# Routing the last row of a sine-attention and mixture-of-experts block as a fifth group, with one load for two sorted tiles

## The chip, the core and the metric

The kernel runs on one core of a Trainium2 chip. The metric is the device time of one launch in microseconds (us). The core has five engines that work through their own instruction lists and meet only at semaphores: PE (TensorE, the matmuls; PEld is its weight load), DVE (VectorE), ACT (ScalarE), POOL (GpSimd) and SP (SyncE, which here only issues DMAs). L731 means line 731 of the kernel before.

## The reference

The input x has 8 rows of 512 tokens with 128 features. Two sublayers follow each other, both behind a layernorm without parameters:

```python
x = x + attention(layernorm(x))   # 16 heads of 8; sin(30 * q.k / sqrt(8)) in place of a softmax
x = x + ffn(layernorm(x))

# ffn, for each token:
expert(x, Wg, Wu, Wd) = silu(x @ Wg.T) * (x @ Wu.T) @ Wd.T          # 128 -> 256 -> 128
probs = sigmoid(x @ Wr.T + rb)                                       # 8 routed experts
out = expert(x, shared weights) + sum over the top 2 e of probs: probs[e] * expert(x, Wg[e], Wu[e], Wd[e])
```

The reference sums over all eight experts with a weight of zero for six of them, so a kernel may compute two experts for each token or all eight.

## The kernel before

**Stages.** The program is written as a sequence of slots (`a` in the code). Each row of the batch has 32 slots for its attention (scores on PE, the sine on ACT, the sum over values on PE), and while row b is in attention, the residual, the second norm, the router and the experts of earlier rows are fitted into the same slots. After 8 x 32 = 256 slots comes the tail (`TAIL`), which has no attention left, only experts. Slot numbers below count from the start of the tail. Every engine's list is written out slot by slot, so an engine that waits holds back all that stands behind it.

**Tiles.** An expert works on a tile of 128 tokens. `gate_up(i)` (L731 to L733) makes 12 matmuls of 128x128: four blocks of hidden columns, each as high weight x high input, high weight x low input, low weight x high input, since every fp32 value is held as two fp16 halves. ACT applies silu (L874), DVE multiplies (`hidden`, L1158), ACT or DVE cuts off the high half (L879, L1165), POOL or DVE makes the low half (`hidden_lo`, L1363 and L1169), and `down(i)` (L746 to L748) makes 6 matmuls, six slots after `gate_up(i)`. Banks and rings are three PSUM banks for each of the two, five `hid`, eight halves.

**Kinds of tile.** A shared tile uses the shared expert. A sparse tile holds 128 rows sorted by expert: routing gives each token two places in a buffer in HBM (`x_sorted`), POOL writes the rows there with indirect DMAs (scatters, L1371), SP loads a tile with a transposing DMA (`load_rows`, L507), and PE takes the weights of the tile's expert at an address held in a register (`piece` adds `bass.ds(place_of[...], P)`; `look_up` fills up to six such registers at a time from a table in SBUF). The result goes to `y_sb` (L1179 on DVE, L886 on ACT), SP stores it (`store_y`, L521), and POOL fetches each token's two results back with indirect DMAs (gathers, L1382), after which `combine` (L1201) adds them, weighted, to the row and SP stores the row (L525). A full tile, of row 7 alone, is a tile of unsorted tokens under one routed expert; DVE adds its result with that expert's weight (L1188), and SP stores each quarter of the row by `store_last` (L529).

**Groups.** Rows are routed in the groups (0,1), (2,3), (4,5) and (6). A group with n token tiles has 2n + 7 sparse tiles at most, and all are computed: 23, 23, 23 and 15. Row 7 is not routed: four shared and 32 full tiles. The plan puts 77 tiles into slots before the tail and 71 into the tail, one in each slot: 31 sparse, 8 shared, 32 full. As long as sparse tiles are there, every third slot of the tail takes a shared or a full tile; slots 46 to 70 hold full tiles alone. Five look-ups stand in the tail, ahead of slots 7, 15, 22, 31 and 40. The last gathers (8, of row 6) stand in slots 57 to 64, beside full tiles.

**Clearing.** `clear` (L511) writes zeros over each `x_sorted` buffer in slots 48 and 50 of the main part, while row 1 is in attention; the keys of row 2 are loaded in slot 52 (`load_keys`, L482), from the same queue, and scores need them from slot 64.

Of the kernel before, what the change touches and what calls it, by code (L numbers as in the profile page):

```python
# [15 lines left out]
P = 128  # L16
# [61 lines left out]
E_TILES = 13  # L78

# [10 lines left out]
ROUTE_GROUPS = [(0, 1), (2, 3), (4, 5), (6,)]  # L90
DENSE = 7
# [4 lines left out]
XT, HR, HB, YR = 5, 5, 8, 6  # L96
# [15 lines left out]
SHARED, SPARSE, FULL = "shared", "sparse", "full"  # L112


def plan():

    shared = [(SLOTS * (j + 1) + S_COPYX2 + 3, (SHARED, j, t, None)) for j in range(ROWS - 1) for t in range(TT)]
    sparse = [(scatter_slot(g, SCATTERS[g]) + 8, (SPARSE, g, i, None)) for g in range(len(ROUTE_GROUPS)) for i in range(GTILES[g])]
# [58 lines left out]

def row_slots():

    out = []  # L180
    for r, i in enumerate(ROUTED_TILES):
        g = TILES[i][1]
        a = scatter_slot(g, SCATTERS[g]) + 1
        if r >= XT:
            a = max(a, GU_SLOT[ROUTED_TILES[r - XT]] + 1)
# [29 lines left out]
def combine_slot(g, row):  # L215
# [4 lines left out]
    return max(last + 8, TAIL + 16) if last + 8 >= TAIL else last + 8  # L220
# [30 lines left out]
BATCH_AT = at([GU_SLOT[TILES.index((SPARSE, g, first, None))] - 1 for g, first, _ in BATCHES])  # L251
# [32 lines left out]
def sine_attention_moe_kernel(nc, x, wq, bq, wk, bk, wv, bv, wo, bo, wgu, wd, wr, rb, ident, out):  # L284
    with ExitStack() as ctx:
# [55 lines left out]
        xt = [sb(f"xt{i}", [P, 2, P], F16) for i in range(XT)]  # L341
# [29 lines left out]
        x_sorted = [dram(f"x_sorted{i}", (MAXT * P, 2 * DM), F16) for i in range(2)]  # L371
        y_sorted = [dram(f"y_sorted{i}", (MAXT * P, DM), F32) for i in range(2)]
# [25 lines left out]
        cleared, scattered, gathered = sem("cleared"), sem("scattered"), sems("gathered", 3)  # L398
# [3 lines left out]
        half_summed, combined, out_stored = sem("half_summed"), sem("combined"), sem("out_stored")  # L402

# [46 lines left out]
        def scattered_by(g):  # L450
            return 16 * (GATHERS_BEFORE[g] + SCATTERS[g])

        @block.sync
        def _(sync):
# [47 lines left out]
            def load_rows(r):  # L502
                _, g, tile, _ = TILES[ROUTED_TILES[r]]
                sync.wait_ge(scattered, scattered_by(g))
                if r >= XT:
                    sync.wait_ge(gu_done, ROUTED_TILES[r - XT] + 1)
                sync.dma_start_transpose(xt[r % XT][:, :, :], x_sorted[g % 2][tile * P:(tile + 1) * P, :]).then_inc(xt_loaded[r % XT], 16)  # L507
# [6 lines left out]
            def store_y(r):  # L514
                i = ROUTED_TILES[r]
                _, g, tile, _ = TILES[i]
                if tile == 0 and g >= 2:
# [3 lines left out]
                sync.dma_start(y_sorted[g % 2][tile * P:(tile + 1) * P, :], y_sb[r % YR][:, :]).then_inc(y_stored[r % YR], 16)  # L521
# [54 lines left out]
        def _(pe):  # L576
# [202 lines left out]
            for a in range(END + 1):  # L779
# [45 lines left out]
                if tail == E_ROUTE:  # L825
                    route(ROWS - 1)
# [639 lines left out]
```

## Time and profile before

| | |
|---|---|
| three runs | 494.1, 496.79, 498.69 us (median 496.79) |
| the profiled execution | 493.97 us |
| its span, first to last instruction | 492.2 us |
| instructions | 13958 |
| tail: from the first `gate_up` of slot 0 to the end | 386.7 to 492.2 us |

The profile is of one execution. Its span is 1.8 us less than that execution's time. A matmul's row in the timeline shows its start and 0.22 us of a pipelined passage, so the spacing of starts tells the pace, not the length of one row.

### The profile page before, as it was taken

What the parts mean: (1) busy time and instruction counts of PE and PEld (TensorE: products, weight loads), DVE (VectorE), ACT (ScalarE), POOL (GpSimd) and SP (SyncE); (2) the same over time, 40 slices, a digit from 0 to 9 for tenths busy, and PEclk for the clock granted to TensorE, in tenths of its full rate; (3) what the DMA queues carried; (4) which work ended last, traced back from release to release, by engine and by line L of the source; (5) the groups of instructions that cost most, each with busy time, mean ns of one, the idle gap of its engine ahead of it and who ended that gap; (6) DMA issues with size and microseconds to landing.
All of it is one profiled execution on the core that took longest, in us unless ns stands there. A gap on an engine that the chain in (4) does not pass through costs nothing.

```text
span 492.2 us, 13958 instructions
## 1 busy us (share of the span) xinstructions
PE 443.7 (90%) x4648; PEld 234.8 (48%) x4648; DVE 289.6 (59%) x1039; ACT 360.8 (73%) x559; POOL 244.4 (50%) x333
## 2 busy tenths in 40 slices
PE   2899899998997969999999999999999898999892
PEld 1322233333322525445454445544544587878892
DVE  6865483352733444748764766574548676346995
ACT  1678989989887848788878876788787455556661
POOL 5452531300474231324888842227888864457661
PEclk9999999999998989999999999999999999999996
DMA  6039569447031663474234944761122422324221
GB/s 165 2 109 247 128 193 336 103 145 178 13 117 45 173 113 99 133 175 80 82 113 117 232 99 130 189 115 60 50 71 71 110 71 62 86 71 108 71 73 33
DMA packets 83763, 56.17 MB, mean 114 GB/s; under 512 B 30320, under 2 KB 78064, under 8 KB 83696
## 3 DMA queue, kind: packets, MB, share of 16 engines
q1 hardware_dynamic: 79392, 47.74, 38.1%
q0 software_dynamic: 3584, 7.35, 5.6%
q8 instruction: 41, 0.67, 0.6%
q10 hardware_dynamic: 720, 0.20, 0.2%
q14 instruction: 26, 0.21, 0.2%
HBM read 22.62 MB, written 27.13 MB: 101 GB/s over the span
## 4 chain that ended last, share of the span: by engine, by line
PE 48%; POOL 16%; DVE 12%; issue 9%; DMA 6%; ACT 4%; SPq 3%; DVEq 0%; ACTq 0%; POOLq 0%
PE o_ps L636 11%; PE score L623 8%; POOL x_sorted L1371 8%; POOL hid_lo L1363 4%; PE g_ps L731 3%; POOL y_back L1382 3%; PE g_ps L733 3%; PE g_ps L732 3%; PE d_ps L746 2%; DMA k_four<-k_minus 2%; DVE x_all L1201 2%; DVE hid L1158 2%; PE score L731 2%; DMA xt<-x_sorted 1%; PE d_ps L748 1%
## 5 line engine op out<-in xcount | busy, mean ns | idle before, releaser
L853 ACT ACTIVATE attn<-score 128x1024 f32<-128x1024 f32 x256 | 256.7, 1027 | 57.5 <-PE score L623 55.7
L1363 POOL TENSOR_TENSOR hid_lo<-hid,hid_hi 128x256 f16<-128x256 f32 x119 | 82.4, 694 | 160.0 <-DVE hid_hi L1165 132.4
L636 PE MATMUL o_ps<-attn,vals 128*32 128x512 f32 x1024 | 138.1, 612 | 0.9 <-ACT o_t L860 0.7
L623 PE MATMUL score<-queries,keys 64*128 64x512 f16 x512 | 98.0, 389 | 4.1 <-ACT attn L853 3.1
L1158 DVE SCALAR_TENSOR_TENSOR hid<-g_ps,gate 128x256 f32<-128x256 f32 x102 | 43.0, 422 | 71.2 <-ACT gate L874 69.7
L623 PEld LDWEIGHTS score<-queries,keys 64*128 64x128 f16 x512 | 24.0, 93 | 121.7 <-issue 77.0
L874 ACT ACTIVATE gate<-g_ps 128x256 f32<-128x256 f32 x102 | 39.2, 384 | 20.9 <-PE g_ps L733 14.7
L731 PE MATMUL g_ps<-xt,w_hi 128*128 128x128 f16 x272 | 50.9, 220 | 3.8 <-DMA xt<-x_sorted 3.7
L732 PE MATMUL g_ps<-xt,w_hi 128*128 128x128 f16 x272 | 50.9, 220 | 0.0
L733 PE MATMUL g_ps<-xt,w_lo 128*128 128x128 f16 x272 | 50.9, 220 | 0.0
L746 PE MATMUL d_ps<-w_hi,hid_hi 128*128 (+1 forms) x200 | 39.9, 223 | 4.7 <-DVE y_sb L1179 1.7
L747 PE MATMUL d_ps<-w_hi,hid_lo 128*128 (+1 forms) x200 | 39.2, 220 | 0.0
L748 PE MATMUL d_ps<-w_lo,hid_hi 128*128 (+1 forms) x200 | 39.2, 220 | 0.0
L636 PEld LDWEIGHTS o_ps<-attn,vals 128*32 128x32 f32 x1024 | 20.3, 108 | 32.4 <-issue 29.9
L879 ACT ACTIVATE hid_hi<-hid 128x256 f16<-128x256 f32 x69 | 28.3, 411 | 9.4 <-DVE hid L1158 9.1
L874 ACT ACTIVATE gate<-score 128x256 f32<-128x256 f32 x46 | 17.5, 380 | 18.3 <-PE score L733 17.3
L746 PEld LDWEIGHTS d_ps<-w_hi,hid_hi 128*128 128x128 f16 x200 | 19.5, 97 | 23.7 <-issue 23.2
L1179 DVE COPY y_sb<-d_ps 128x128 f32<-128x128 f32 x51 | 14.6, 286 | 26.7 <-PE d_ps L748 26.6
L1158 DVE SCALAR_TENSOR_TENSOR hid<-score,gate 128x256 f32<-128x256 f32 x46 | 19.3, 419 | 18.3 <-ACT gate L874 17.3
L731 PEld LDWEIGHTS g_ps<-xt,w_hi 128*128 x272 | 26.6, 98 | 7.1 <-issue 5.6
L1348 POOL TENSOR_TENSOR rstd<-var_eps,minus_half 128x4 f32<-128x4 f32 x16 | 16.8, 1047 | 26.5 <-DVE var_eps L954 15.5
L1165 DVE CAST hid_hi<-hid 128x256 f16<-128x256 f32 x79 | 26.5, 335 | 2.7
(215 smaller groups left out, 976.0 us busy)
## 6 DMA issues: line engine op xcount, KB each, us to landing
y_sorted<-y_sb SPq DMA_DIRECT2D x84, 64.0 KB, 1.8
q_four<-q_parts SPq DMA_DIRECT2D x14, 256.0 KB, 2.6
queries<-q_four SPq DMA_DIRECT2D x14, 256.0 KB
k_four<-k_minus SPq DMA_DIRECT2D x14, 256.0 KB
keys<-k_four SPq DMA_DIRECT2D x14, 256.0 KB
x_sorted<-zeros SPq DMA_DIRECT2D x2, 1472.0 KB, 10.5
queries<-q_three SPq DMA_DIRECT2D x14, 192.0 KB
keys<-k_three SPq DMA_DIRECT2D x14, 192.0 KB
```

The lines of the kernel that those rows point to most:

```text
L623: mm = pe.matmul(score[h][:, i, :], keys[b % 2][rows, 2 * j + h, kt * P:(kt + 1) * P], queries[b % 2][rows, 2 * j + h, :], start=True, sto ...
L636: mm = pe.matmul(o_ps[32 * i:32 * i + 32, :], vals[b % 2][:, kt, h:h + 32], attn[k % RING][:, i, :], start=(k == 0), stop=(k == UNITS - 1))
L731: pe.matmul(here, hi_part, hi, start=True, stop=False)
L732: pe.matmul(here, hi_part, lo, start=False, stop=False)
L733: mm = pe.matmul(here, lo_part, hi, start=False, stop=True)
L746: pe.matmul(here, hi, hi_part, start=(c == 0), stop=False)
L748: mm = pe.matmul(here, hi, lo_part, start=False, stop=(c == CH - 1))
L853: act.activation(attn[k % RING][:, 2 * (u % 2):2 * (u % 2) + 2, :], score[u % 2][:, :, :], ACT.Sin, scale=SIN_SCALE).then_inc(sined, 1)
L874: act.activation(gate[i % 2][:, :], gu_bank(i)[:, 0:HID], ACT.Silu, scale=UNSCALE).then_inc(gate_ready, 1)
L1158: dve.scalar_tensor_tensor(out=hid[i % HR][:, :], in0=gu_bank(i)[:, HID:2 * HID], scalar=UNSCALE * HSCALE, in1=gate[i % 2][:, :], op0=ALU. ...
L1363: pool.tensor_tensor(hid_lo[i % HB][:, :], hid[i % HR][:, :], hid_hi[i % HB][:, :], ALU.subtract).then_inc(lo_by_pool, 1)
L1371: pool.indirect_dma_start(out=x_sorted[g % 2], out_offset=bass.IndirectOffsetOnAxis(ap=place[g][c][:, tile:tile + 1], axis=0), in_=x_pack[ ...
```

## The change

Row 7 becomes a fifth routed group. Its 32 full tiles and their way through the accumulating read go; 15 sparse tiles take their place, with a ranking on PE in tail slot 15, the dispatch on DVE in slots 16 to 18 and 23, eight scatters on POOL in slots 18 to 25, and eight gathers in slots 65 to 72. The combine of row 7 stands in slots 78 and 79, and the row is stored whole behind it. The tail has 54 tiles in slots 0 to 53: 46 sparse and 8 shared, with a shared tile in every eighth slot and in slot 53. Look-ups stand ahead of slots 5, 12, 18, 25, 32, 35, 42 and 49. One transposing load brings two sorted tiles (256 rows of 512 bytes), into three buffers of two tiles in place of five of one. The fifth group has a third `x_sorted` and `y_sorted`; the third clearing stands in slot 52, ahead of the keys' load. The combine of row 3 moves from slots 16 and 17 to 24 and 25. Gathers keep their form.

```diff
--- before.py
+++ after.py
+E_PREFIX, E_DISPATCH, E_SCATTER = 15, 16, 18
...
-ROUTE_GROUPS = [(0, 1), (2, 3), (4, 5), (6,)]
-DENSE = 7
+ROUTE_GROUPS = [(0, 1), (2, 3), (4, 5), (6,), (7,)]
...
-XT, HR, HB, YR = 5, 5, 8, 6
+XT, HR, HB, YR = 3, 5, 8, 6
...
 def scatter_slot(g, k):
-    return SLOTS * (ROUTE_GROUPS[g][-1] + 1) + S_SCATTER + k
+    last = ROUTE_GROUPS[g][-1]
+    return TAIL + E_SCATTER + k if last == ROWS - 1 else SLOTS * (last + 1) + S_SCATTER + k
...
-    late = [tile for _, tile in shared]
-    dense = [(SHARED, DENSE, t, None) for t in range(TT)] + [(FULL, DENSE, t, e) for t in range(TT) for e in range(ROUTED)]
     a = TAIL
-    while sparse or late or dense:
+    while sparse or shared:
         ready = sparse and sparse[0][0] <= a
-        other = not ready or (a - TAIL) % 3 == 0
-        if late and other:
-            tiles.append(late.pop(0))
-            slots.append(a)
-        elif a >= TAIL + E_TILES and dense and other:
-            tiles.append(dense.pop(0))
+        if shared and shared[0][0] <= a and (not ready or (a - TAIL) % 8 == 0):
+            tiles.append(shared.pop(0)[1])
             slots.append(a)
         elif ready:
...
+LOADS = [range(RANK[TILES.index((SPARSE, g, k))], RANK[TILES.index((SPARSE, g, min(k + 1, GTILES[g] - 1)))] + 1)
+         for g in range(len(ROUTE_GROUPS)) for k in range(0, GTILES[g], 2)]
...
-    return max(last + 8, TAIL + 16) if last + 8 >= TAIL else last + 8
+    return max(last + 8, TAIL + 24) if last + 8 >= TAIL else last + 8
...
-        xt = [sb(f"xt{i}", [P, 2, P], F16) for i in range(XT)]
+        xt = [sb(f"xt{i}", [P, 2, 2 * P], F16) for i in range(XT)]
...
-        x_sorted = [dram(f"x_sorted{i}", (MAXT * P, 2 * DM), F16) for i in range(2)]
-        y_sorted = [dram(f"y_sorted{i}", (MAXT * P, DM), F32) for i in range(2)]
+        x_sorted = [dram(f"x_sorted{i}", (MAXT * P, 2 * DM), F16) for i in range(3)]
+        y_sorted = [dram(f"y_sorted{i}", (n * P, DM), F32) for i, n in enumerate((MAXT, MAXT, GTILES[-1]))]
...
+            def load_rows(n):
+                ranks = LOADS[n]
+                _, g, tile = TILES[ROUTED_TILES[ranks[0]]]
+                sync.wait_ge(scattered[g == len(ROUTE_GROUPS) - 1], scattered_by(g))
+                if n >= XT:
+                    sync.wait_ge(gu_done, ROUTED_TILES[LOADS[n - XT][-1]] + 1)
+                sync.dma_start_transpose(xt[n % XT][:, :, 0:len(ranks) * P],
+                                         x_sorted[sorted_at(g)][tile * P:(tile + len(ranks)) * P, :]).then_inc(xt_loaded[n % XT], 16)
...
-            def store_last(t):
-                wait_read(sync, TILES.index((FULL, DENSE, t, ROUTED - 1)))
-                sync.dma_start(out_rows[:, DENSE, t], x_tile(DENSE, t)).then_inc(out_stored, 16)
...
-                if a in (SLOTS + 16, SLOTS + 18):
+                if a in (SLOTS + 16, SLOTS + 18, SLOTS + 20):
                     clear((a - SLOTS - 16) // 2)
...
                 if kind == SPARSE:
-                    r = RANK[i]
-                    pe.wait_ge(xt_loaded[r % XT], 16 * (r // XT + 1))
-                    hi, lo = xt[r % XT][:, 0, :], xt[r % XT][:, 1, :]
+                    n = LOAD_OF[RANK[i]]
+                    first = (RANK[i] - LOADS[n][0]) * P
+                    pe.wait_ge(xt_loaded[n % XT], 16 * (n // XT + 1))
+                    hi, lo = (xt[n % XT][:, half, first:first + P] for half in range(2))
...
+                if tail == E_PREFIX:
+                    ranks(len(ROUTE_GROUPS) - 1)
...
-                if kind == FULL:
-                    dve.wait_ge(weight_ready, ROWS)
-                    wait_read(dve, TILES.index((FULL, row, t, e - 1) if e else (SHARED, row, t, None)))
-                    scale = weight[len(ROUTE_GROUPS) % 2][:, t, e:e + 1]
...
+                if tail == E_DISPATCH:
+                    parts(len(ROUTE_GROUPS) - 1)
+                if tail == E_DISPATCH + 1:
+                    places(len(ROUTE_GROUPS) - 1)
+                if tail == E_DISPATCH + 2:
+                    tile_experts(len(ROUTE_GROUPS) - 1)
+                if tail == E_DISPATCH + 7:
+                    shares(len(ROUTE_GROUPS) - 1)
...
-                    pool.wait_ge(cleared, 32)
+                    pool.wait_ge(cleared, 48)
```

## Rows read from the trace of the kernel before

**Rows 1.** The page, part 2: granted clock of PE in tenths, 40 slices.

```profile
PEclk9999999999998989999999999999999999999996
```

**Rows 2.** Busy time by stretch of the tail: sum in us (instructions), PEclk, DMA, GB/s.

```profile
core 0: us, PE busy (x) PEld busy (x) DVE busy (x) ACT busy (x) POOL busy (x), PEclk, DMA share, GB/s
...
397.00:445.00 48.00, 44.11 (x623) 38.11 (x622) 25.25 (x81) 28.77 (x94) 25.72 (x37) 1.00 0.29 74
...
463.00:484.50 21.50, 18.06 (x312) 17.48 (x312) 20.85 (x68) 12.86 (x36) 13.02 (x15) 1.00 0.22 60
484.50:492.20 7.70, 1.44 (x12) 1.20 (x12) 1.57 (x5) 0.00 (x0) 0.00 (x0) 0.50 0.14 43
```

**Rows 3.** Timeline of PE: first `down` matmuls of slots 31 to 34, one `gate_up` last.

```profile
432.70 0.22 PE L746 MATMUL d_ps<-w_hi,hid_hi 128*128 x1 [0.88 <-POOL hid_lo L1363]
...
434.24 0.22 PE L733 MATMUL g_ps<-xt,w_lo 128*128 128x128 f16 x1
434.46 0.22 PE L746 MATMUL score<-w_hi,hid_hi 128*128 x1
...
435.99 0.22 PE L746 MATMUL score<-w_hi,hid_hi 128*128 128x128 f16 x1
...
437.00 0.22 PE L746 MATMUL d_ps<-w_hi,hid_hi 128*128 x1
```

**Rows 4.** Timeline of PE: first `gate_up` rows of slots 0, 45 and 70.

```profile
386.69 0.22 PE L731 MATMUL g_ps<-x_t,w_hi 128*128 128x128 f16 x1
...
451.84 0.22 PE L731 MATMUL score<-x_t,w_hi 128*128 128x128 f16 x1
...
479.50 0.22 PE L731 MATMUL g_ps<-x_t,w_hi 128*128 128x128 f16 x1
```

**Rows 5.** Timeline of DVE: `hidden` of the tiles in slots 22, 31 and 40.

```profile
422.32 0.42 DVE L1158 SCALAR_TENSOR_TENSOR hid<-g_ps,gate 128x256 f32<-128x256 f32 x1 [1.79 <-ACT gate L874]
...
434.91 0.42 DVE L1158 SCALAR_TENSOR_TENSOR hid<-g_ps,gate 128x256 f32<-128x256 f32 x1 [2.21 <-ACT gate L874]
...
446.72 0.42 DVE L1158 SCALAR_TENSOR_TENSOR hid<-g_ps,gate 128x256 f32<-128x256 f32 x1 [1.09 <-issue]
```

**Rows 6.** Chain that ended last, around the look-up ahead of slot 15.

```profile
409.49 1.27 issue
```

**Rows 7.** Timeline of SP: one load, one store, the last row store.

```profile
430.88 1.17 SPq L507 DMA_TRANSPOSE xt<-x_sorted  x1
432.10 0.58 SPq L521 DMA_DIRECT2D y_sorted<-y_sb  x1
...
484.44 0.38 SPq L525 DMA_DIRECT2D out<-x_all  x1
```

**Rows 8.** Timeline of POOL: a low half, a scatter, the last gather.

```profile
392.38 0.68 POOL L1363 TENSOR_TENSOR hid_lo<-hid,hid_hi 128x256 f16<-128x256 f32 x1
393.23 0.99 POOL L1371 DMA_INDIRECT x_sorted<-x_pack,place3a  x1 [0.17 <-issue]
...
476.55 0.94 POOL L1382 DMA_INDIRECT y_back<-y_sorted,place3b  x1 [0.30 <-issue]
```

**Rows 9.** Timeline of DVE and SP: row 6's combine; the last store.

```profile
481.15 1.95 DVE L1201 SCALAR_TENSOR_TENSOR x_all<-y_back,share3a,x_all 128x128 f32<-128x128 f32 x4
...
483.29 1.12 DVE L1201 SCALAR_TENSOR_TENSOR x_all<-y_back,share3b,x_all 128x128 f32<-128x128 f32 x4
...
486.67 0.33 SPq L529 DMA_DIRECT2D out<-x_all  x1
```

**Rows 10.** Page, part 6: y stores and clearings, us from issue to landing.

```profile
y_sorted<-y_sb SPq DMA_DIRECT2D x84, 64.0 KB, 1.8
...
x_sorted<-zeros SPq DMA_DIRECT2D x2, 1472.0 KB, 10.5
```

**Rows 11.** Busy time by stretch where row 2's keys are loaded; columns as in rows 2.

```profile
82.00:84.00 2.00, 2.00 (x24) 0.83 (x21) 1.61 (x11) 1.83 (x3) 0.67 (x1) 1.00 1.15 347
...
92.00:94.00 2.00, 2.00 (x22) 0.69 (x18) 1.07 (x6) 1.86 (x3) 0.91 (x1) 1.00 0.09 26
```

More of the change, by code:

```diff
@@ L107, in scatter_slot @@
 def scatter_slot(g, k):
-    return SLOTS * (ROUTE_GROUPS[g][-1] + 1) + S_SCATTER + k
+    last = ROUTE_GROUPS[g][-1]
+    return TAIL + E_SCATTER + k if last == ROWS - 1 else SLOTS * (last + 1) + S_SCATTER + k
 SCATTERS = [2 * TT * len(rows) for rows in ROUTE_GROUPS]
-SHARED, SPARSE, FULL = "shared", "sparse", "full"
+SHARED, SPARSE = "shared", "sparse"
 def plan():
-    shared = [(SLOTS * (j + 1) + S_COPYX2 + 3, (SHARED, j, t, None)) for j in range(ROWS - 1) for t in range(TT)]
-    sparse = [(scatter_slot(g, SCATTERS[g]) + 8, (SPARSE, g, i, None)) for g in range(len(ROUTE_GROUPS)) for i in range(GTILES[g])]
+    shared = [(TAIL + E_TILES if j == ROWS - 1 else SLOTS * (j + 1) + S_COPYX2 + 3, (SHARED, j, t)) for j in range(ROWS) for t in range(TT)]
+    sparse = [(scatter_slot(g, SCATTERS[g]) + 8, (SPARSE, g, i)) for g in range(len(ROUTE_GROUPS)) for i in range(GTILES[g])]
     tiles, slots = [], []
@@ L250 @@
 ROWS_AT, Y_AT = at(ROW_SLOT), at(Y_SLOT)
-BATCH_AT = at([GU_SLOT[TILES.index((SPARSE, g, first, None))] - 1 for g, first, _ in BATCHES])
+BATCH_AT = at([GU_SLOT[TILES.index((SPARSE, g, first))] - 1 for g, first, _ in BATCHES])
 TURNED = 6
@@ L402, in sine_attention_moe_kernel, with sorted_at @@
         half_summed, combined, out_stored = sem("half_summed"), sem("combined"), sem("out_stored")
+        def sorted_at(g):
+            return 2 if g == len(ROUTE_GROUPS) - 1 else g % 2
         def x_row(b):
@@ L450, in scattered_by @@
         def scattered_by(g):
+            if g == len(ROUTE_GROUPS) - 1:
+                return 16 * SCATTERS[g]
             return 16 * (GATHERS_BEFORE[g] + SCATTERS[g])
@@ L515, in store_y @@
                 i = ROUTED_TILES[r]
-                _, g, tile, _ = TILES[i]
-                if tile == 0 and g >= 2:
+                _, g, tile = TILES[i]
+                if tile == 0 and 2 <= g < len(ROUTE_GROUPS) - 1:
                     for row in range(len(ROUTE_GROUPS[g - 2])):
@@ L565, in _ @@
                     store_row(ROUTE_GROUPS[g][row], combined_rows(g, row))
-                for t in range(TT):
-                    if D_SLOT[TILES.index((FULL, DENSE, t, ROUTED - 1))] == a:
-                        store_last(t)
-            sync.wait_ge(out_stored, 16 * (ROWS - 1 + TT))
+            sync.wait_ge(out_stored, 16 * ROWS)
             sync.wait_ge(q_stored, 64 * (ROWS - 1))
@@ L705, in piece @@
             def piece(i, part):
-                kind, row, t, e = TILES[i]
+                kind, row, t = TILES[i]
                 if kind == SPARSE:
                     return part[:, :, :].rearrange("p e n -> p (e n)")[:, bass.ds(place_of[row, t], P)]
-                return part[:, own(e + 1 if kind == FULL else 0), :]
+                return part[:, own(0), :]
             def gate_up(i):
-                kind, row, t, e = TILES[i]
+                kind, row, t = TILES[i]
                 if kind == SPARSE:
-                    r = RANK[i]
-                    pe.wait_ge(xt_loaded[r % XT], 16 * (r // XT + 1))
-                    hi, lo = xt[r % XT][:, 0, :], xt[r % XT][:, 1, :]
+                    n = LOAD_OF[RANK[i]]
+                    first = (RANK[i] - LOADS[n][0]) * P
+                    pe.wait_ge(xt_loaded[n % XT], 16 * (n // XT + 1))
+                    hi, lo = (xt[n % XT][:, half, first:first + P] for half in range(2))
                 else:
@@ L1171, in read_down @@
             def read_down(i):
-                kind, row, t, e = TILES[i]
+                kind, row, t = TILES[i]
                 dve.wait_ge(down_done, i + 1)
@@ L1292, in _ @@
                     j = b - 1
-                    last = j in GROUP_OF and ROUTE_GROUPS[GROUP_OF[j]][-1] == j
+                    last = ROUTE_GROUPS[GROUP_OF[j]][-1] == j
                     if s == S_RES:
```

44 lines of the change are left out of this document (18 added, 26 removed).

## The prediction, made before the changed kernel ran

> **What bounds the kernel now.** I read the page first. PE is busy nearly throughout and its granted clock is at full level, 2.4 GHz, except in the last slice [rows 1], so the clock is no term of the sum before the last microseconds. The change touches the tail, so I cut the tail into stretches. From 397 to 445 us, where two slots of three are sparse, PE starts 623 matmuls in 48 us; from 463 to 484.5, where all tiles are full, 312 in 21.5 us [rows 2]. In the first stretch a matmul comes every 77 ns, in the second every 69 (and there DVE, 20.85 of 21.5 us busy, holds it up with combines). PE is called busy in both, so the busy share hides the question that decides here: what does a sparse tile cost PE, and what a full one?
>
> The timeline of PE answers it. The `down` matmuls of two sparse slots and then two others begin at 432.70, 434.46, 435.99 and 437.00 [rows 3]. The first two distances, 1.76 and 1.53 us, are sparse tiles; the third, 1.01 us, is a full one: 18 matmuls of 56 ns. Between the last `gate_up` matmul of a sparse tile (434.24) and the next `down` (434.46) lie 0.22 us in which PE waits for no other engine in the profile. I take that time as the instruction stream of PE itself: each weight address of a sparse tile comes from a register, which a full tile doesn't need. A sparse tile behind a full one runs nearly as fast as the full one, since the stream gets ahead while matmuls run; the next sparse tile pays for both.
>
> I fit that with two prices, Ts for a sparse tile and Td for a shared or full one between sparse ones. Ts is the mean of the two distances, 1.65 us. `hidden` of the tiles of slots 22, 31 and 40 starts at 422.32, 434.91 and 446.72 [rows 5]: 12.59 and 11.81 us for nine slots, mean 12.20, each with six sparse tiles, three full and one look-up. A look-up holds PE 1.27 us, in the chain that ended last [rows 6]. So 6 Ts + 3 Td = 10.93, and Td = 0.35 us: a full tile between sparse ones costs PE's stream almost nothing. Over slots 0 to 44 this gives 31 x 1.65 + 14 x 0.35 + 5 x 1.27 = 62.4 us, and the trace has 451.84 - 386.69 = 65.15 [rows 4]. The rest, 2.75 us, is row 7's norm and routing on the way, and the scatters.
>
> **The change, part by part.**
>
> *Fewer tiles in the tail.* Between the first tile of the tail and the last lie 46 sparse and 7 shared ones: 46 x 1.65 + 7 x 0.35 = 78.4 us. Eight look-ups in place of five: 8 x 1.27 = 10.2 us. The rest stays at 2.75 us. Together 91.3 us. The nearest rows put the sparse price between 1.53 and 1.76, which is 5 us either way on 46 tiles.
>
> *Dispatch of row 7.* PE's ranking waits for the choice on DVE, and some twenty small instructions come in between the `hidden` of slots 15 to 23. No row of the tail has them. At nothing they hide, since a slot of 1.65 us leaves DVE more than half its time; at 4 us they hide nowhere. I take 1.5 us. The scatters: POOL spends 0.17 + 0.99 + 0.68 us and the step between on a scatter and a low half [rows 8], some 2.0 us a slot against 1.65, so it falls behind by 8 x 0.35 = 2.8 us, and `down` comes six slots after `gate_up`, which covers that. Zero, with up to 3 us if it doesn't.
>
> *One load for two tiles.* SP now takes 1.17 + 0.58 us and two small steps, 1.89 us, for each sparse tile [rows 7], and beside 1.22 us a slot that was close but not last: PE's pauses are not waits for loads. The trace shows no load of 256 rows. Its hold on SP lies between 1.17 us (it is one instruction) and 2.34 (it is twice the work). The nearest rows are plain ones: 64 KB held SP for 0.58 us and 256 KB for 0.38 [rows 7], so size didn't lengthen it; I take 1.2. A pair then costs 1.2 + 2 x 0.66 = 2.5 us, 1.26 a tile, and is hidden behind PE's 1.65. With the old loads it would be 1.89, and SP would be last, so this part pays for itself only by preventing a loss. Three buffers of two keep at least three tiles loaded ahead, some 5 us. The Trainium skill ("DMA: Bandwidth & Descriptors", Rules for kernel authors) says that transfers under 64 KB are mostly overhead and should be joined. The two store rows agree with it, and by it the third rival below is the less likely.
>
> *The third clearing.* The DMA engines are full (share 1.15, 347 GB/s) while the two clearings and row 2's keys move, and only empty at 92 to 94 us [rows 11], when the scores of row 2 are about to start. Another 1.47 MB, ahead of the keys in the queue, at 347 GB/s is 4.3 us; a clearing landed after 10.5 us [rows 10]. At most 1 us of slack: +3.3 us on the whole run, between 0 (if the keys had longer) and 4.3.
>
> *The end.* Now the gathers of row 6 lie beside full tiles, and behind the last tile only 486.67 to 492.2, 5.5 us, is left [rows 9]. After it, all of row 7's return is bare. With the last `gate_up` at T: T + 0.7 its matmuls, + 1.2 silu, product and low half, + 3.3 for row 5's combine, which stands there on DVE and for which SP waits before the last y stores (481.15 to 483.29, and 1.12) [rows 9], + 1.6 SP's row store and three y stores, + 1.8 landing [rows 10]: T + 8.6. Then eight gathers on POOL at 0.94 + 0.30 us [rows 8], 10 us; landing, with no row of its own, 1.8 as the y store (1 to 4); two halves of the combine at 1.12 us, 2.3; and the end as now, 5.5, with 1.2 for 256 KB instead of 64 (by rows 10, 8.7 us for 1408 KB more). Together T + 29.4.
>
> *The sum.* The first tile of the tail starts at 386.69 + 3.3 = 390.0. T = 390.0 + 91.3 + 1.5 = 482.8, although there are 17 tiles fewer: it was 479.50 [rows 4]. The span is 482.8 + 29.4 = 512.2 us, the time with the 1.8 us around the span 514.0, against 493.97 for the profiled execution: +20. That execution was faster than any of the three runs shown and 2.8 us under their median; +20 on the median is 516.8. I take 515.
>
> **The rivals.**
>
> *PE at matmul pace (faster).* If the pauses between sparse tiles are covered when many stand in a row (a stream that runs ahead, or weights found sooner), Ts falls to the 1.01 us of rows 3 and the tail is counted in tiles: 53 x 1.01 + 10.2 + 2.75 + 1.5 = 68.0 in place of 92.8, 24.8 us less: 490. Its place is `gate_up` and `down` of sparse tiles, its price 4.6 us for each 0.1 us of Ts, and from Ts under 1.21 the change wins. For it: the sparse tile behind a full one does run so. Against: the second one doesn't, and nothing is left to run ahead of. The Trainium skill ("TensorE: Matmul & The Clock Gate", Wait — 56ns, not 53.3ns?) gives 55.6 ns from start to start for 128 columns at full clock; by it 18 matmuls take 1.00 us whatever their weights, and the tail would cost what this rival says. The full tiles here agree with it, the sparse ones don't.
>
> *Partly covered (no change).* Ts of 1.3, because waits for the low half, which I count into Ts, fall away: 46 x 0.35 = 16 us less, 499.
>
> *SP becomes last.* The load of two holds SP for 2.34 us: a pair is 3.66, a tile 1.83 in place of 1.65, 46 x 0.18 = 8 us more, 523.
>
> *It doesn't do what it says.* The tile counts come from constants, not from the inputs, so 54 tiles are certain, and the third buffer lets row 7's scatters go without waiting for group (4,5). I give this nothing.
>
> **How the numbers follow.** Forecast 0.66 (508 to 521, by Ts, the clearing, and the landings), SP last 0.12, partly covered 0.13, matmul pace 0.09. The range from 499 to 523 leaves out the matmul pace and the tips of the others. About 1% is what a measurement of this kernel tells from no change: the three runs lie 4.6 us apart. Under 491.8 us is the matmul pace alone, 0.09; 491.8 to 501.8 the partly covered case, 0.13; the rest, 0.78, is slower.
>
> **What would show it.** On PE's timeline, runs of seven sparse tiles with `down` starts 1.6 to 1.7 us apart and no wait for a load; the last `gate_up` near 483; eight bare gathers after it, PE idle, over 25 us to the end; scores of row 2 late by some 3 us; SP's load rows near 1.2 us. I am wrong if sparse tiles in a row come every 1.2 us or less, or if loads hold SP over 2 us.

## The result and the profile after

The changed kernel takes 506.54 us (median of 10 runs, 505.11 to 510.27), the kernel before 496.76 (10 runs, 493.6 to 498.69). The ratio is 1.0217 (95% interval 1.018 to 1.0254): slower by some 2%, or 10 us. The interval is clear of 1, but it doesn't say on which side of 2% the loss lies. Here and in all that follows, executions that took over 1.5% more than the fastest of their kernel are left out of medians and ratios.

The profiled execution of the changed kernel took 509.86 us, 3.3 above its median; that of before stands 2.8 under its own. So the two traces lie 15.9 us apart (span 508.1 against 492.2), and 6 us of that is the choice of executions. The fastest execution, 505.11 us, has a mean granted clock of 0.973 and the slowest, 510.27, has 0.964, though between them the order isn't strict (505.38 us at 0.967). Where two traces are compared below, the medians decide how much a cause is worth, and the traces where it sits.

The page, its first line and the granted clock in 40 slices (before: [rows 1]):

```profile
span 508.1 us, 13355 instructions
...
PEclk9999899889999989999999999999999999999975
```

There are 600 instructions fewer in all, and the span is longer. The clock row points at two places. The last two slices, 25 us, are at 0.7 and 0.5, and the slices from 89 to 114 us, like the one from 51 to 64 us, are at 0.8 where before has 0.9. I cut the run at three places: `hidden` of the first tail tile, `hidden` of the last tile, and the end.

| from the traces, us | before | after | difference |
|---|---|---|---|
| start to `hidden` of slot 0 | 387.98 | 394.65 | +6.7 |
| slot 0 to the last tile (71 and 54 tiles) | 92.8 | 89.4 | -3.5 |
| last tile to the end | 11.4 | 24.1 | +12.7 |

**The tail.** Stretches of it (columns as in [rows 2]):

```profile
397.00:445.00 48.00, 43.40 (x547) 35.53 (x547) 27.78 (x97) 25.12 (x81) 31.80 (x42) 1.00 0.35 91
459.00:484.00 25.00, 22.77 (x280) 18.19 (x279) 13.51 (x38) 13.09 (x46) 11.42 (x13) 1.00 0.40 103
484.00:508.10 24.10, 2.22 (x28) 1.58 (x25) 8.28 (x29) 1.58 (x6) 10.83 (x12) 0.58 0.29 80
```

PE starts a matmul every 88 and 89 ns in the first two (before: 77 and 69 [rows 2]), at full clock. Its timeline shows the same as single steps, the first `down` matmuls of successive sparse tiles (L751 is L746 of before):

```profile
437.36 0.22 PE L751 MATMUL score<-w_hi,hid_hi 128*128 x1
...
438.96 0.22 PE L751 MATMUL score<-w_hi,hid_hi 128*128 x1
...
442.14 0.22 PE L751 MATMUL score<-w_hi,hid_hi 128*128 x1
```

The second row is one tile behind the first, 1.60 us, and the third two tiles behind the second, (442.14 - 438.96)/2 = 1.59 us a tile, where a full one took 1.01 [rows 3]. No look-up stands between them. In the chain that ended last, the look-ups are pieces called issue, PE waiting for nothing that the profile shows. Here are those ahead of slots 25 and 35 (start, us):

```profile
434.58 1.10 issue
...
451.65 0.94 issue
```

The one ahead of slot 32 has 0.96 us, those ahead of slots 42 and 49 have 0.51 and 0.37. The `gate_up`s on either side of these five look-ups start 2.58, 2.43, 2.50, 3.24 and 1.78 us apart; in the 3.24 PE also waits for DVE's low half. PE's longest waits from 395 to 484 us:

```profile
PE score L751 <- issue: 3.7, 4, 1.4
PE score L751 <- DVE hid_lo L1175: 1.7, 1, 1.7
PE d_ps L751 <- issue: 1.5, 2, 1.1
```

With one more of 0.2 us, all that is called issue sums to 5.4 us for eight look-ups. That is less than 1.27 us each [rows 6]. SP in the same stretch, a pair load and a y store behind it:

```profile
437.43 1.19 SPq L517 DMA_TRANSPOSE xt<-x_sorted  x1
438.73 0.52 SPq L532 DMA_DIRECT2D y_sorted<-y_sb  x1
```

This load of 256 rows holds SP 1.19 us, one of 128 rows 1.17 [rows 7].

**The end.** The last `gate_up` starts at 482.72. POOL, SP and DVE behind it:

```profile
487.24 0.94 POOL L1390 DMA_INDIRECT y_back<-y_sorted,place3b  x1 [0.30 <-issue]
491.75 0.94 POOL L1390 DMA_INDIRECT y_back<-y_sorted,place4a  x1 [3.57 <-issue]
...
500.50 0.95 POOL L1390 DMA_INDIRECT y_back<-y_sorted,place4b  x1 [0.30 <-issue]
```

```profile
487.59 0.39 SPq L536 DMA_DIRECT2D out<-x_all  x1
488.03 1.49 SPq L532 DMA_DIRECT2D y_sorted<-y_sb  x3
492.64 13.09 SPq L536 DMA_DIRECT2D out<-x_all  x2
```

```profile
485.25 1.13 DVE L1201 SCALAR_TENSOR_TENSOR x_all<-y_back,share2a,x_all 128x128 f32<-128x128 f32 x4
486.42 1.15 DVE L1201 SCALAR_TENSOR_TENSOR x_all<-y_back,share2b,x_all 128x128 f32<-128x128 f32 x4
...
503.00 1.14 DVE L1201 SCALAR_TENSOR_TENSOR x_all<-y_back,share4a,x_all 128x128 f32<-128x128 f32 x4 [10.39 <-DMA y_back<-y_sorted,place4b]
504.18 1.14 DVE L1201 SCALAR_TENSOR_TENSOR x_all<-y_back,share4b,x_all 128x128 f32<-128x128 f32 x4
```

Read across: DVE ends row 5's combine at 487.57, SP can store that row at 487.59 and only then the last three y tiles, POOL may gather from 491.75, eight gathers 1.25 us apart, the last one landed at 503.00, the two halves of the combine, and the store. PE's last matmul starts at 486.64; in all the time behind it PE does nothing.

**The main part.** The keys of row 2, which SP issues behind the clearings:

```profile
76.85 10.08 SPq L522 DMA_DIRECT2D x_sorted<-zeros  x3
86.98 4.30 SPq L490 DMA_DIRECT2D keys<-k_three  x1
```

and, in another view of the same kernel, the stretches in which they are missed:

```profile
96.00:100.00 4.00, 0.34 (x3) 0.13 (x2) 0.93 (x4) 0.67 (x1) 1.26 (x1) 0.86 0.76 127
100.00:104.00 4.00, 4.00 (x22) 1.58 (x20) 0.29 (x1) 2.05 (x2) 0.00 (x0) 0.50 0.00 0
```

PE waits from 96.05 to 99.71 us, and in the stretch behind that its granted clock is 0.50, the lower level of 1.2 GHz; from 104 to 108 it is 0.79. In before the same stretches have 1.00, and the DMA engines have hardly anything to do at 92 us [rows 11]. The first sine of row 3, which comes behind this wait, starts at 142.6 us, in before at 133.6. Not all of that is the clearing's: SP issues the first clearing at 76.85, in before at 74.27. In this execution PE had already waited 1.92 us for DVE's norm, until 57.92, and its granted clock was 0.58 from 58 to 62 us; in before that wait has 0.7 us and the clock is 1.00.

### The profile page after: what moved, and what is told of

The parts are those of the page before. It is cut to its first block, busy times and chain, and to the rows that moved or that the text cites. A ratio compares the mean times of both kernels' runs of the same rounds, so it can differ in the third digit from the quotient of the medians.

```text
span 508.1 us, 13355 instructions
## 1 busy us (share of the span) xinstructions
PE 440.7 (87%) x4347; PEld 222.9 (44%) x4347; DVE 279.1 (55%) x1015; ACT 352.6 (69%) x540; POOL 252.4 (50%) x337
## 4 chain that ended last, share of the span: by engine, by line
PE 59%; DVE 10%; issue 9%; DMA 7%; POOL 6%; ACT 4%; SPq 3%; POOLq 0%; DVEq 0%; ACTq 0%
PE o_ps L640 14%; PE score L627 9%; PE g_ps L736 5%; PE d_ps L751 4%; PE g_ps L738 4%; PE g_ps L737 3%; POOL x_sorted L1379 3%; PE score L736 3%; DMA k_four<-k_minus 3%; DVE hid L1164 2%; PE d_ps L753 2%; PE d_ps L752 2%; PE score L751 2%; DVE x_all L1201 2%; PE r_ps L653 1%
## 5 line engine op out<-in xcount | busy, mean ns | idle before, releaser
L1371 POOL TENSOR_TENSOR hid_lo<-hid,hid_hi 128x256 f16<-128x256 f32 x107 | 74.3, 695 | 152.2 <-DVE hid_hi L1171 129.5
L1164 DVE SCALAR_TENSOR_TENSOR hid<-g_ps,gate 128x256 f32<-128x256 f32 x96 | 40.6, 423 | 71.0 <-ACT gate L881 70.6
L736 PE MATMUL g_ps<-xt,w_hi 128*128 128x128 f16 x276 | 52.6, 219 | 2.2 <-DMA xt<-x_sorted 1.8
L881 ACT ACTIVATE gate<-g_ps 128x256 f32<-128x256 f32 x96 | 37.0, 386 | 24.7 <-PE g_ps L738 20.7
L737 PE MATMUL g_ps<-xt,w_hi 128*128 128x128 f16 x276 | 52.4, 219 | 0.0
L751 PE MATMUL d_ps<-w_hi,hid_hi 128*128 (+1 forms) x188 | 38.3, 224 | 3.5 <-DVE y_sb L1185 1.7
L752 PE MATMUL d_ps<-w_hi,hid_lo 128*128 (+1 forms) x188 | 37.6, 220 | 0.0
L753 PE MATMUL d_ps<-w_lo,hid_hi 128*128 (+1 forms) x188 | 37.5, 220 | 0.0
L1164 DVE SCALAR_TENSOR_TENSOR hid<-score,gate 128x256 f32<-128x256 f32 x35 | 14.7, 421 | 26.0 <-ACT gate L881 26.0
L751 PEld LDWEIGHTS d_ps<-w_hi,hid_hi 128*128 128x128 f16 x188 | 18.3, 97 | 23.8 <-issue 21.7
L881 ACT ACTIVATE gate<-score 128x256 f32<-128x256 f32 x35 | 13.5, 384 | 21.8 <-PE score L738 20.6
L738 PEld LDWEIGHTS g_ps<-xt,w_lo 128*128 x276 | 26.8, 97 | 0.5
```

The lines of the kernel that those rows point to most:

```text
L736: pe.matmul(here, hi_part, hi, start=True, stop=False)
L737: pe.matmul(here, hi_part, lo, start=False, stop=False)
L738: mm = pe.matmul(here, lo_part, hi, start=False, stop=True)
L751: pe.matmul(here, hi, hi_part, start=(c == 0), stop=False)
L752: pe.matmul(here, lo, hi_part, start=False, stop=False)
L753: mm = pe.matmul(here, hi, lo_part, start=False, stop=(c == CH - 1))
```

## The experiments

Every time is a median beside runs of the kernel before on the same chip, whose median was 496.47, 496.27 and 496.36 us in the three batches. The ratios are worked out from the single runs and can differ by up to 0.2% from the quotient of two medians. The changed kernel wasn't run again in these batches, so a difference to it is one between medians of two batches, whose kernels before agree within 0.5 us. A name that begins with b_ is the kernel before with one edit, one with a_ the changed kernel.

**The third clearing alone, added to before (b_clear3).**

```diff
-        x_sorted = [dram(f"x_sorted{i}", (MAXT * P, 2 * DM), F16) for i in range(2)]
+        x_sorted = [dram(f"x_sorted{i}", (MAXT * P, 2 * DM), F16) for i in range(3)]
...
-                if a in (SLOTS + 16, SLOTS + 18):
+                if a in (SLOTS + 16, SLOTS + 18, SLOTS + 20):
...
-                    pool.wait_ge(cleared, 32)
+                    pool.wait_ge(cleared, 48)
```

> The kernel before, with a third buffer cleared in slot 52, ahead of row 2's keys, and nothing else; the third buffer is not used. My theory of the clearing: the keys of row 2 land 4.3 us later, the scores of row 2 wait, and nothing gives that back: 4 to 6 us over the kernel before (ratio 1.008 to 1.012). The traces of before and after already stand 6.7 us apart at the first tile of the tail, so up to 6.7 is possible. Rival: the shift comes from the pair loads or from another execution's spread: ratio 1.000 to 1.003.

Measured: 500.16 us, 1.0075 (1.0046 to 1.0103), 3.7 us more. SP's first keys load ends at 91.42 in place of 84.27 us, and PE's timeline has

```profile
100.43 0.61 PE L623 MATMUL score<-queries,keys 64*128 64x512 f16 x2 [4.46 <-issue]
```

The wait is 4.5 us, about what 1.47 MB take, and in the stretch behind it the granted clock is 0.50, as in the changed kernel. The time came out below the 4 to 6 us that I expected.

**The third clearing behind the keys, in the changed kernel (a_clear_late).** The slots are 48, 50 and 54.

```diff
-                if a in (SLOTS + 16, SLOTS + 18, SLOTS + 20):
-                    clear((a - SLOTS - 16) // 2)
+                if a in (SLOTS + 16, SLOTS + 18, SLOTS + 22):
+                    clear((a - SLOTS - 15) // 3)
```

> The changed kernel with the third clearing moved from slot 52 to slot 54, behind the load of row 2's keys. My theory: the keys land as before, so 4 to 6 us less than the changed kernel: ratio to before 1.009 to 1.014. Rival, the shift is not the clearing's place but its bytes (it delays later loads instead) or another part: ratio stays at 1.018 to 1.025.

Measured: 499.97 us, 1.0066 (1.004 to 1.0092): 6.6 us less than the changed kernel (7.5 by the two ratios). The stretch from 100 to 104 us:

```profile
100.00:104.00 4.00, 3.95 (x34) 1.59 (x32) 1.28 (x3) 3.43 (x4) 0.00 (x0) 1.00 0.06 19
```

Neither the wait nor the slow clock is there. The clearing itself is free; its place before the keys is what costs: more than the 4.3 us of the transfer, since after the wait the matmuls also run at the lower clock.

The traces give its price apart from all else. From the issue of the first clearing to the first sine of row 3, eight of them need 58.5 to 59.7 us: before, b_pairs, b_pairs_batch12, b_xt7, b_static, a_clear_late, a_shared_last_clear and a_end. The six with the third clearing ahead of the keys need 65.4 to 66.5 us: b_clear3 66.5, the changed kernel 65.8, and a_single, a_static, a_shared_last and a_row5_late. That is some 6.5 us in either kernel, of which PE's wait is 3.2 to 4.5. The medians agree with it for the changed kernel. That they show only 3.7 for b_clear3 isn't explained.

**Pair loads alone, added to before (b_pairs).** `LOADS`, `LOAD_OF`, three buffers of two tiles and `load_rows(n)` as in the change.

> The kernel before, with one transposing load for two sorted tiles and three buffers of two. My theory: PE's own instruction stream is last in the tail, not SP, so the time stays: within 2 us (ratio 0.996 to 1.004). Rival, SP's queue (1.89 us a sparse tile) is what spaces the sparse tiles of before: 31 tiles of the tail come 0.2 to 0.6 us closer, 6 to 15 us less (ratio 0.97 to 0.99).

Measured: 488.87 us, 0.9838 (0.9807 to 0.987), 7.6 us less. My theory fell: I had given pair loads nothing in before. The rival didn't hold either, since it put the gain in the tail: slot 0 to the last tile takes 91.9 us in place of 92.8, and the gain is there before the tail begins. The first sine of row 3 starts at 133.6 us in both traces, that of row 5 at 234.3 in before and at 229.3 here: 5.0 of the 5.5 us by which the two spans differ. (Before's profiled execution was 2.8 us under its median, which is why the medians differ by more.) PE's waits from 174 to 184 us, in before:

```profile
PE g_ps L731 <- DMA xt<-x_sorted: 3.7, 1, 3.7
```

There is no wait at all in that view of b_pairs. The same stretch by engine, before and then b_pairs:

```profile
174.00:184.00 10.00, 6.29 (x48) 2.06 (x45) 3.35 (x11) 4.03 (x6) 3.13 (x4) 0.84 0.60 97
```

```profile
174.00:184.00 10.00, 10.00 (x107) 5.28 (x104) 4.90 (x19) 8.50 (x13) 4.31 (x5) 1.00 0.57 98
```

More than twice the matmuls in the same 10 us. The reason stands in SP's queue, before:

```profile
155.92 6.42 SPq L507 DMA_TRANSPOSE xt<-x_sorted  x5
...
171.21 0.32 SPq L482 DMA_DIRECT2D keys<-k_three  x1
...
172.90 7.07 SPq L507 DMA_TRANSPOSE xt<-x_sorted  x3
```

b_pairs:

```profile
156.21 3.90 SPq L513 DMA_TRANSPOSE xt<-x_sorted  x3
168.90 0.31 SPq L487 DMA_DIRECT2D keys<-k_three  x1
...
170.60 2.50 SPq L513 DMA_TRANSPOSE xt<-x_sorted  x2
```

In the main part SP also carries the queries, keys and values of the next row. Here five loads of one tile hold it for 6.4 us, and a sixth follows while SP waits for row 4's keys to be stored; in b_pairs three loads of six tiles hold it for 3.9. The keys are asked for 2.3 us sooner. Behind them before loads three tiles one by one, and the third of these loads, from 175.5 us on, holds SP 4.51 us in place of 1.2; PE's wait for its tile ends at 180.08, just behind that hold. In b_pairs two loads go out there in 2.50 us. What lengthened that one load isn't shown.

**Single loads in the changed kernel (a_single).** `LOADS` has one tile in each entry, `XT` is 5.

> The changed kernel with one load for each sorted tile and five buffers, as before. My theory: SP at 1.89 us a sparse tile is now last instead of PE at 1.65: 46 tiles x 0.24 = 11 us more at most, less what the eight shared tiles and the look-ups give back (8 x (0.35 + 1.27) = 13 us of slack, which SP can use): 0 to 11 us over the changed kernel, 4 likeliest; ratio to before 1.02 to 1.045. Rival, loads were never near the limit and the pair loads cost nothing and bring nothing: ratio 1.018 to 1.025.

Measured: 513.11 us, 1.0336 (1.0291 to 1.0381), 6.6 us over the changed kernel (5.9 by the two ratios). The tail hardly moved: 89.8 us from slot 0 to the last tile, against 89.4. I had said that SP at 1.89 us a tile would be last there. It isn't: 46 x 1.89 = 86.9 us fits into 89.4, and shared tiles and look-ups leave SP time. As in before, PE waits in the main part, from 150 to 200 us:

```profile
PE g_ps L736 <- DMA xt<-x_sorted: 4.2, 2, 3.6
```

From the first sine of row 3 to that of row 5 it needs 101.5 us, the changed kernel 98.2.

**Seven single buffers in before (b_xt7).** If PE's wait near 175 us is for want of buffers, more of them should give the gain of pairs; if it is the number of instructions on SP, they shouldn't.

```diff
-XT, HR, HB, YR = 5, 5, 8, 6
+XT, HR, HB, YR = 7, 5, 8, 6
```

> The kernel before with seven load buffers of one tile in place of five, one load for each tile. The pair loads alone took 8 us off the kernel before, and the traces place some 6 of them in the fifth row of attention (from the first sine of its slot 0 to the next row's: 56.8 against 50.2 us), where PE waits 3.7 us for a load and its clock falls. Theory of the lead: six tiles are loaded or under way there instead of five, so seven single buffers do the same: 4 to 8 us less, ratio 0.984 to 0.992. Rival, the fewer instructions on SP's queue do it: seven buffers change little, ratio 0.997 to 1.003.

Measured: 498.34 us, 1.0031 (0.9995 to 1.0067), no gain, so my lead theory fell here. (The 56.8 and 50.2 us in it are counted between sines that don't match in the two traces; the right count is the 5.0 us above.) SP's queue, and PE's wait from 160 to 185 us:

```profile
156.49 9.00 SPq L507 DMA_TRANSPOSE xt<-x_sorted  x7
...
174.64 0.32 SPq L482 DMA_DIRECT2D keys<-k_three  x1
```

```profile
PE score L623 <- DMA keys<-k_four: 3.9, 1, 3.9
```

Seven loads go out ahead of the keys, which come 3.4 us later than in before; now PE waits for them in place of the tile. The wait changes its name and stays. So it isn't the number of tiles loaded ahead; pair loads help because they are fewer instructions on SP.

**Fixed weights.** Each sparse tile takes the weights of an expert fixed by its place, at a constant address, so the routed part of the output isn't that of the reference. All matmuls, loads and look-ups stay. The same edit in both kernels:

```diff
                 if kind == SPARSE:
-                    return part[:, :, :].rearrange("p e n -> p (e n)")[:, bass.ds(place_of[row, t], P)]
+                    return part[:, t * ROUTED // GTILES[row], :]
```

In the changed kernel (a_static):

> The changed kernel, where each sparse tile takes its weights at an address fixed in the program (expert t x 8 / tiles of the group) in place of the one in a register, so the routed experts are not those of the tokens; the look-ups of the registers stay, and so do all loads, scatters and gathers. My theory (PE's stream with a register for each weight address spaces sparse tiles by 1.65 us): they come every 1.0 us as far as PE goes, then SP (1.26 us a tile) or ACT is last, 46 x 0.39 = 18 us less than the changed kernel; ratio to before 0.98 to 0.99. Rival, waits for the low half or for loads space them: under 3 us less, ratio 1.015 to 1.025.

Measured: 486.4 us, 0.9821 (0.9775 to 0.9868), 20.1 us less than the changed kernel. The first matmuls of a sparse `gate_up`, and the first of the `down` that follows:

```profile
435.67 0.22 PE L736 MATMUL score<-xt,w_hi 128*128 128x128 f16 x1
435.73 0.22 PE L737 MATMUL score<-xt,w_hi 128*128 128x128 f16 x1
...
436.34 0.22 PE L751 MATMUL d_ps<-w_hi,hid_hi 128*128 128x128 f16 x1
```

Twelve matmuls start from 435.67 on before the one at 436.34, one each 0.06 us, and the next sparse `gate_up`s start at 436.68, 437.68 and 438.69: 18 matmuls of 56 ns. The Trainium skill ("TensorE: Matmul & The Clock Gate", Wait — 56ns, not 53.3ns?) gives 55.6 ns for 128 columns at full clock, and the trace agrees once the addresses are fixed. The tail shrinks from 89.4 to 70.1 us. It isn't all at that pace: from 422 to 434 us tiles still come every 1.85 to 1.98 us, and there PE waits 4.3 us for POOL's low half, which stands between the scatters of row 7.

In before (b_static):

> The kernel before with the same fixed weight addresses (the routed experts are not those of the tokens; look-ups stay). My theory: PE's price of a sparse tile falls to 1.0 us, but SP's 1.89 us a sparse tile is then last, 31 x 1.89 = 58.6 us against 65 us for the stage, so only 3 to 6 us less: ratio 0.987 to 0.995, and the changed kernel with fixed addresses is no slower than this one or faster. Rival, the addresses cost nothing: ratio 1.00.

Measured: 490.56 us, 0.9858 (0.9817 to 0.9898), 5.7 us less than before. Its tail can't gain much: a third of its sparse-phase tiles and all of slots 46 to 70 are at the pace of matmuls already, and where the rest got faster, PE now waits for what SP loads at 1.89 us a tile (loads at 425.38, 427.27 and 429.16). PE's waits in the tail:

```profile
PE score L731 <- DMA xt<-x_sorted: 6.0, 4, 2.4
```

The order of the two kernels turns round. With fixed addresses the changed one is some 4 us faster than before with them, though the intervals overlap; with registers it is 10 us slower. The first lines of the pages count the instructions, here for the changed kernel with fixed addresses:

```profile
span 484.0 us, 12159 instructions
```

That is 1196 fewer than the 13355 with registers, for 99 sparse tiles, and b_static has 12945 in place of 13958, 1013 fewer for 84. Both are 12.1 a tile. A sparse tile changes its weight address 12 times (8 in `gate_up`, 4 in `down`), so this is one register operation at each change. (1.60 - 1.00) us over 12 gives an estimate of 50 ns each.

**Shared tiles last (a_shared_last).** The eight shared tiles wait until no sparse tile is ready, so that the last y rows exist sooner.

```diff
-        if shared and shared[0][0] <= a and (not ready or (a - TAIL) % 8 == 0):
+        if shared and shared[0][0] <= a and not ready:
```

> The changed kernel with the shared tiles of rows 6 and 7 in the tail's last slots, behind all sparse ones. My theory of the bare end: the last sparse tile is done 8 x 0.35 us or more earlier, and eight shared tiles of 1.0 us run while row 7's stores and gathers go on: 3 to 6 us less than the changed kernel; ratio to before 1.010 to 1.017. Rival, the end is set by POOL's queue (row 6's gathers, 477 to 488 us, stand ahead of row 7's), which row 5's combine and not the last tile releases: 0 to 2 us less, ratio 1.017 to 1.022.

Measured: 507.46 us, 1.0218 (1.0185 to 1.0251): nothing gained, as the rival says. SP and POOL:

```profile
487.72 0.39 SPq L536 DMA_DIRECT2D out<-x_all  x1
488.15 1.05 SPq L532 DMA_DIRECT2D y_sorted<-y_sb  x2
```

```profile
491.60 0.96 POOL L1390 DMA_INDIRECT y_back<-y_sorted,place4a  x1 [1.67 <-DMA y_sorted<-y_sb]
```

The y tiles are ready sooner, but their stores stand behind row 5's store on SP, which waits for DVE's combine until 487.72. So it is less POOL's queue, the place where the rival had it: POOL is through with row 6's gathers and the low halves behind them at 489.93, and then waits 1.67 us for a y store to land. Together with the late clearing (a_shared_last_clear):

> Both moves: the shared tiles last, and the third clearing behind row 2's keys. My theory: the gains add, 8 to 11 us less than the changed kernel, so it stands at the kernel before: ratio 0.997 to 1.006. Rival, as for the single moves: ratio over 1.010.

Measured: 501.74 us, 1.0117 (1.0081 to 1.0154): the 5.7 us of the clearing, and no more.

**Row 5's combine in slot 60, behind everything (a_row5_late).**

```diff
+    if g == len(ROUTE_GROUPS) - 3 and row == 1:
+        return TAIL + 60
     return max(last + 8, TAIL + 24) if last + 8 >= TAIL else last + 8
```

> The changed kernel with row 5's combine and the row store behind it moved from slots 54 to 56 into slots 60 to 62, so that SP does not wait for it before the last y stores. Theory: the last y stores, and with them row 7's gathers, start 2 to 3 us earlier (they start 5 us after the last matmul now): ratio to before 1.013 to 1.018 against 1.0217. Rival, POOL (busy with row 6's gathers to 488 us) is what holds them: ratio 1.020 to 1.023.

Measured: 505.49 us, 1.0173 (1.0115 to 1.023). That is 1.1 us under the changed kernel, and the intervals overlap. In its trace row 6's last gather ends at 484.15, and row 7's first one comes

```profile
486.75 0.95 POOL L1392 DMA_INDIRECT y_back<-y_sorted,place4a  x1 [2.60 <-issue]
```

SP's last y store now ends at 484.32. The last `gate_up` starts at 478.76, so the first gather comes 8.0 us behind it, where it came 9.0 us behind it in the changed kernel. The combine's place is worth 1 us, less than the 2 to 3 that I expected, and the time alone can't tell theory and rival apart.

**The whole end put in order (a_end).** Shared tiles last, clearing late, and row 4's combine four slots earlier, for which POOL waited before it could gather row 6, with row 5's in slot 56.

```diff
+    if g == len(ROUTE_GROUPS) - 3:
+        return TAIL + 56 if row else last + 4
     return max(last + 8, TAIL + 24) if last + 8 >= TAIL else last + 8
```

> The changed kernel with shared tiles last, the third clearing behind row 2's keys, row 4's combine four slots earlier (row 6's gathers wait for it) and row 5's combine in slot 56, behind the last y store. Theory: shared tiles last brought nothing because SP's wait for row 5's combine and POOL's queue held the last gathers; with both out of the way row 7's gathers start 4 to 7 us earlier than with the two moves before: ratio to before 0.998 to 1.004 against 1.0117. Rival, the last sparse tile itself sets the end: 1.008 to 1.012. Neither theory lets it beat the kernel before with pair loads (0.984), since 20 us of row 7's return stay bare.

Measured: 496.08 us, 0.9985 (0.9952 to 1.0019). POOL:

```profile
469.01 0.94 POOL L1392 DMA_INDIRECT y_back<-y_sorted,place3b  x1 [0.30 <-issue]
...
478.46 0.96 POOL L1392 DMA_INDIRECT y_back<-y_sorted,place4a  x1 [1.10 <-issue]
```

Row 6 is fetched while PE still works, and row 7's first gather starts 2.8 us behind the `hidden` of the last tile (475.67) in place of 7.8. 5.7 us come back against a_shared_last_clear. From that gather to the end it is still 16.4 us, in which nothing but gathers, combine and store goes on. So a routed last row, with everything around it mended, reaches the time of before, and stays 7 us above before with pair loads.

**Pair loads and one look-up for two groups of tiles (b_pairs_batch12).** `BATCH` is 12 in place of 6.

> The kernel before with pair loads and look-ups of twelve registers in place of six. With my price of 1.27 us a look-up, the tail has three in place of five: 2.5 us less than the pair loads alone, or about 1 us if most of a look-up is its twelve or six single loads: ratio 0.978 to 0.982 against 0.984 for the pair loads. Rival, look-ups hide in the attention slots and cost by the register: ratio 0.983 to 0.986.

Measured: 487.59 us, 0.9814 (0.9757 to 0.9871). 1.3 us under b_pairs, with intervals that overlap, so nothing is shown of the look-ups. b_pairs and this one are the versions with the true weights that beat both kernels, by 1.6% and 1.9% of before.

## Why the prediction was right, and where it wasn't

The sign and the mechanism were right: the tail is bound by PE's own instruction stream, 17 tiles fewer gain almost nothing, and row 7's return is bare. The size was +18 on the median, and it is +10. That lies within 499 to 523, but under the 508 to 521 that I held likeliest, and that it came so near is in part luck: two terms that were wrong in opposite directions, pair loads and the clearing, share in it. The medians give this balance:

| part, us | predicted | measured | from |
|---|---|---|---|
| pair loads | 0 | -7.6 (-6.6 in the changed kernel) | b_pairs, a_single |
| third clearing | +3.3 | +6.6 (+3.7 on before) | a_clear_late, b_clear3 |
| row 7 routed: tail and end | +17 | +11.1 | a_clear_late less b_pairs |

Of the 6 us by which the last row is off, the profiled executions place 3.4 in the tail and 4.0 in the end (together 7.4, since they aren't executions of median time).

**Ts of 1.65 us.** Right: 1.60 on the timeline, and with fixed addresses the 1.00 of matmuls. The rival of matmul pace is refuted, and a_static shows what it would have given: 486.4 us, where I worked out 490. I had taken the pauses as PE's instruction stream from a gap without a releaser; that test makes it shown.

**Look-ups at 1.27 us.** Too high: 0.94 to 1.10 us at three and 0.51 and 0.37 at two of the five that I followed, and all of PE's waits called issue sum to 5.4 us, where I had 10.2. Dispatch on PE (+1.5) can't be read off by itself: 78.4 + 5.4 + 2.75 = 86.6 us, an estimate, leaves 2.8 of the 89.4 that the tail took, and PE's waits for DVE's `hidden` and low half (1.1 and 1.7 us) are in them too.

**T = 482.8.** The last `gate_up` starts at 482.72, but that is two errors that cancel: the tail began 3.4 us later than I said and ran 3.4 us shorter.

**Scatters at nothing.** Held: among PE's longest waits in the tail those for POOL's low half sum to 0.9 us. It held because PE was slow: in a_static they sum to 4.3 us.

**Pair loads at nothing.** This is the step that failed: "PE's pauses are not waits for loads". It is true in the tail, where I read it, and b_static shows that they become waits for loads when PE gets faster. But the change touches every load, 53 of 99 sparse tiles lie before the tail, and there I never looked. The trace of before had the row: PE waits 3.7 us for `xt` at 174 to 184 us, and its granted clock falls to 0.84 there. The load's hold of 1.2 us for 256 rows was right (1.19, median of all 52 loads). The longest hold of a single load in before, 4.51 us, stands just at that wait. My statement that SP would be last in the tail with single loads was wrong as well (a_single).

**The third clearing at +3.3 us.** The wait was sized about rightly (3.7 us in the changed kernel, 4.5 in b_clear3), but I stopped at its end. PE is idle in it and comes back at half clock: from the first sine of row 2 to that of row 3 the changed kernel needs 42.3 us, before 39.6. I had written that the clock is no term of the sum before the last microseconds. That was the wrong premise, and [rows 1] spoke against it: two slices in the middle of before are at 0.8, and the trace has 0.61 from 156 to 160 us and 0.60 from 180 to 184, each behind a wait of PE.

**The end, T + 29.4.** It is T + 25.4. The first gather came at T + 9.0 (I said 8.6), but not by the terms that I added up: row 5's combine, for which I had 3.3, is worth 1 us (a_row5_late), and I had left out the last `down`s, with which PE goes on until T + 4.1. Eight gathers took 9.7 us (10), landing 1.5 (1.8), the combine 2.3 (2.3). The last store, 505.34 to 508.1, took 2.8 us where I had 6.7: I carried over the 5.5 us that before needs there and added size. In before's waits SP stands 3.7 us for PE's sequencer behind the last store; in the changed kernel, where PE's last matmul starts 18.7 us before that store, that wait is 0.2.

**On the medians.** I added the sum, 20 us, to before's median and took 2 off. The traces do stand 15.9 us apart; the other 6 us are that the one execution was a quick one of its kernel and the other a slow one.

The traces of a_single and the changed kernel stand only 2.2 us apart, the medians 6.6. That is again the choice of executions: one lies 0.8 us under its median, the other 3.3 over.

Left open: why the clearing costs 6.6 us in one kernel by the medians and 3.7 in the other, where the traces have 6.5 in both; what holds the one load of before for 4.51 us; what SP waits for at PE's sequencer at the end of before. Gathers of row 7 split over two queues, or stored y rows in another order, weren't tried.

## What to carry to other kernels

Price a tile by what its engine must execute, register arithmetic included, before you count tiles: here 54 tiles take nearly as long as 71. When a change touches a kind of instruction, read every stage in which that kind stands, and every queue that it shares, not only the stage that the change is about; the largest gain here lay 200 us ahead of it. And when work moves to the end of a kernel, its return (store, gather, combine, store) stops being hidden, and each thing that stands ahead of it on any queue is paid in full.

## What the runs showed of the hardware

A transposing load of 256 rows of 512 bytes holds SP's queue 1.19 us (median of the 52 loads of the changed kernel), and one of 128 rows 1.17 (median of the 84 of before): between these two sizes the hold is by the instruction. It can be far longer in a busy queue: 4.51 us for one load of before, behind the loads of row 4's keys. A y store behind such a load holds 0.50 to 0.58 us.

After a wait of 3.66 us PE's granted clock was 0.50 for a whole stretch of 4 us, and 0.79 in the next, so a wait can cost more than it lasts: 6.5 us here. It is so in the changed kernel and b_clear3, which clear ahead of the keys; before, b_pairs and a_clear_late, which don't, have 1.00 in that stretch. The clock also fell behind shorter waits: in the changed kernel PE was busy 1.79 of the 4 us from 54 to 58, with 1.92 us as its longest wait, and had 0.58 from 58 to 62; in before it was busy 1.39 of the 4 us from 152 to 156 and had 0.61 in the next four.

Twelve register operations for 18 matmuls of 128 columns lengthen a tile from 1.00 to 1.60 us, an estimated 50 ns each. Behind a shared tile part of that is gone: in the changed kernel 18 matmuls of sparse tiles behind the shared `gate_up` of slot 32 start from 448.74 to 449.72 us, one each 58 ns.
